# Attention core: four PSUM banks for row scores and two for key scores, where there were three and three

## The chip, the core and the metric

The kernel runs on one core of a Trainium2 chip. The metric is the device time of one execution in microseconds (us). The kernel before was run three times: 2832.25, 2832.31 and 2833.94 us, median 2832.31 us.

## What is computed

The reference is a Macaron block: half a transformer layer, a bidirectional Mamba layer, and half the same transformer layer again. The change lies in the attention of the transformer layer, which runs twice (prefixes f0 and f1 in the names). With B = 4 sequences, S = 1024 tokens, D = 128, 16 heads of 8, in 4 groups:

```
xr = rope(rms_norm(x))
Q = xr @ Wq;  K = xr @ Wk;  V = xr @ Wv
scores = einsum('bghsd,bgtd->bghst', Q, K) / sqrt(8)
mask = triu(-1e9, k=1)
attn = softmax(scores + mask, axis=-1)
out = einsum('bghst,bgtd->bghsd', attn, V)
h = x + out @ Wo
h = h + moe(rms_norm(h))          # 8 experts, the best 2 of each token
```

## The kernel before

Each half layer is a chain of phases with a barrier between them: `attn_prep` (norm, rope, Q, K and V), `attn_core`, `attn_out`, `moe`. All of the change is in `attn_core`, which is built twice, as f0c and f1c.

**Units and slots.** A unit is one sequence and one group of four heads: NUNIT = 16 units. Each unit has SLOTS = 36 slots: nine fills f = 0 to 8 (table P2, each a bank of 512 columns of the causal score triangle), and for each fill the four heads. The softmax needs the maximum of each row before the exponential, so scores are computed twice:

- *Row scores* (`pass1`, line 671): queries on the partitions, 48 rows of bf16 parts contracted. VectorE reads each bank and keeps the maximum (`reduce_fill`, lines 858 and 861, 16 plain reductions of a whole bank and some masked ones per unit). There are 576 such fills, and TensorE runs LEAD = 52 fills ahead of the slot it is in.
- *Key scores* (`pass2`, line 688): keys on the partitions, with the maximum subtracted inside the matmul. ScalarE takes the exponential of each bank into `probs` (line 835).
- *Values* (`values`, line 713): float32 matmuls of `probs` with V into `psO`, two banks, in halves of a fill. They follow the key scores by one or two fills.

**Order of TensorE.** TensorE's list is fixed by the loops from line 781 on. In every slot q it issues the key scores of q, then one row fill, and in most odd slots values after them. When a unit is complete, ScalarE copies `psO` to `oT` (line 841). That copy stands in ScalarE's list behind the exponential of slot 4 and ahead of that of slot 5. The values of fill 0, which overwrite `psO`, stand in TensorE's list behind slot 7 and wait for the copy (semaphore `s_ev`, line 710). Turned banks of the last unit are made at slots 9 and 29 (line 731), the maxima are turned at slot 24 (line 723), stored to HBM and loaded back as rows of `QS` before the next unit starts.

**PSUM.** Eight banks: `psO` has two; `ps1` is a ring of ROWS = 3 for row fills and every other short-lived result (turned maxima, turned units, the output projection and the router); `ps2` is a ring of three for key scores. The two waits that keep the rings safe are the ones to follow:

```
                if n >= ROWS:
                    await_turn(pe, n - ROWS)
                bank = ps1[n % ROWS]
...
                if n >= 3:
                    pe.wait_ge(s_ex, n - 2)
                bank = ps2[n % 3]
```

The first makes row fill n wait until turn n-3 of the ring was read, by VectorE in nearly all cases. The second makes key scores n wait until exponential n-3 has ended.

In the text below K4 is the key scores of slot 4 of a unit, R4 the row fill that is issued in slot 4, E4 the exponential of slot 4, and V0 the values of fill 0.

Of the kernel before, what the change touches and what calls it, by code (L numbers as in the profile page):

```python
# [7 lines left out]
ACT = mybir.ActivationFunctionType  # L8
# [6 lines left out]
P = 128  # L15
NB, S, D = 4, 1024, 128
TB = S // P
# [8 lines left out]
BANK = 512  # L26
# [366 lines left out]
def attn_core(nc, net, pre, prepare):  # L393
# [6 lines left out]
    s_p1f, s_p1r, s_p2f, s_ex = sem("rows_scored"), sem("rows_read"), sem("keys_scored"), sem("exp_done")  # L400
# [11 lines left out]
    PAIR = 2 * len(P1)  # L412

    LEAD, FIRST, TURN_O, TURN_M, TURN_P = 52, 40, 9, 24, 29
    ROWS, MROWS = 3, 2 * 2 * TB
    with ExitStack() as ctx:
        sb = lambda n, s, d=F32: ctx.enter_context(nc.sbuf_tensor(pre + n, s, d))
        pb = lambda n, s, d=F32: ctx.enter_context(nc.psum_tensor(pre + n, s, d))
        probs = sb("probs", [P, HPG, 3, BANK])
# [17 lines left out]
            raw, parts = sb("raw", [P, 2, NW, FF]), sb("parts", [P, 2, NW, 2, FF], F32R)  # L437
            zero = sb("zero", [P, 4, RW])
        ps1 = [pb(f"ps1_{k}", [P, BANK]) for k in range(ROWS)]
        ps2 = [pb(f"ps2_{k}", [P, BANK]) for k in range(3)]  # L440
        psO = pb("psO", [P, S])
        block = ctx.enter_context(nc.Block())

# [19 lines left out]
        def steps(u, q):  # L463

            out = []
            for b in range(NB):
                d = SLOTS * u + q - (NFILL - LEAD) - SINCE[b]
                out += [(b,) + step for step, at in AT.items() if at == d]
            return out
# [52 lines left out]
        def diagonals(*fills):  # L522

            return sum(s0 == j * P for f in fills for j, s0, _, _ in P2[f])

        @block.gpsimd
        def _(pool):
# [46 lines left out]
            for u in range(NROUND):  # L574
                for f in range(NF):
                    for b, i in sends(u, f):
                        send(b, i)
                    for q in range(HPG * f, HPG * f + HPG):
                        for b, step, *_ in steps(u, q):
                            if step == "power":  # L580
                                power(b)
                    if u >= NUNIT:
                        continue
                    if f == 4 and u + 1 < NUNIT:
                        split_maxima(u + 1)
                    if prepare and f in (1, 3) and u < NE * NW // 2:
                        split_expert(2 * u + (f == 3))
                    for j, s0, _, c in P2[f]:
                        if s0 == j * P:

                            pool.wait_ge(s_ex, SLOTS * u + HPG * (f + 1))
                            tile = probs[:, :, f % 3, c:c + P]
                            pool.affine_select(out=tile, in_=tile, compare_op=ALU.is_ge, fill=0.0, base=0,  # L593
                                               pattern=[[0, HPG], [1, P]], channel_multiplier=-1).then_inc(s_mk, 1)
# [62 lines left out]
        def _(pe):  # L657
# [17 lines left out]
            def pass2(u, f, hu):  # L675

                g = u % GROUPS
                k = 2 * g + hu // 2
                r = 64 * (hu % 2)
                n = SLOTS * u + HPG * f + hu  # L680
                if f == 0 and hu == 0:
                    pe.wait_ge(s_nml[u % 2], 64 * (u // 2 + 1))
                if n >= 3:
                    pe.wait_ge(s_ex, n - 2)
                bank = ps2[n % 3]
                for j, s0, s1, c in P2[f]:

                    ins = pe.matmul(bank[:, c:c + s1 - s0], KS[r:r + 64, g, j * P:(j + 1) * P],  # L688
                                    QS[r:r + 64, k, s0:s1], start=True, stop=True)
                ins.then_inc(s_p2f, 1)  # L690
# [90 lines left out]
            for u in range(NROUND):  # L781
                for q in range(SLOTS):
                    if q == TURN_M and u + 1 < NUNIT:
                        turn_maxima(u + 1)
                    if q == TURN_O and 1 <= u <= NUNIT:
                        turn_unit(u - 1, 0)
                    if q == TURN_P and 1 <= u <= NUNIT:
                        turn_unit(u - 1, 1)
                    for step in steps(u, q):
                        route(*step)  # L790
                    if u < NUNIT:
                        pass2(u, q // HPG, q % HPG)
                    if fill_at(u, q) < NFILL:
                        pass1(fill_at(u, q))
                    if q % HPG == 1 and q > 2 * HPG and u < NUNIT:
                        if halves(q // HPG - 2)[1]:
                            values(u, q // HPG - 2, 1)
                    if q % HPG == HPG - 1:
                        if q > HPG and u < NUNIT:
                            values(u, q // HPG - 1, 0)  # L800
                        elif q < HPG and 1 <= u <= NUNIT:
                            values(u - 1, NF - 1, 0)
                            values(u - 1, NF - 1, 1)
                    if q == SLOTS - 1 and u < NUNIT:
                        values(u, NF - 2, 1)

        @block.scalar
        def _(act):
            def route(b, step, *half):

                if step == "exp":
                    act.wait_ge(s_lgm, b + 1)
                    act.activation(ex[:, :, :], lm[:, :, :], ACT.Exp).then_inc(s_e, 1)
                if step not in BY_ACT:
                    return
                n, h = number[(b, step) + half], half[0]
                act.wait_ge(s_p1f, n + 1)
                if step == "A":
                    if b:
                        act.wait_ge(s_p1f, number[b - 1, "H", h] + 1)  # L820
                    out = aoT[:, h * BANK:(h + 1) * BANK]
                else:
                    out = net.yT[:, b * S + h * BANK:b * S + (h + 1) * BANK]
                act.activation(out, ps1[n % ROWS][:, :], ACT.Copy).then_inc(s_p1a, 1)

            for u in range(NROUND):
                for q in range(SLOTS):
                    f, hu = divmod(q, HPG)
                    if u < NUNIT:
                        n = SLOTS * u + q  # L830
                        if hu == 0 and NF * u + f >= 3:
                            act.wait_ge(s_pvf, NF * u + f - 2)
                        act.wait_ge(s_p2f, n + 1)
                        w = sum(s1 - s0 for _, s0, s1, _ in P2[f])
                        act.activation(probs[:, hu, f % 3, 0:w], ps2[n % 3][:, 0:w], ACT.Exp,  # L835
                                       scale=DK ** -0.5).then_inc(s_ex, 1)
                    if q == HPG and 1 <= u <= NUNIT:
                        act.wait_ge(s_pvf, NF * u)
                        if u >= 2:
                            act.wait_ge(s_p1f, number["unit", u - 2, 1] + 1)  # L840
                        act.activation(oT[:, :], psO[:, :], ACT.Copy).then_inc(s_ev, 1)  # L841
                    for step in steps(u, q):
                        route(*step)
# [1153 lines left out]
def program(nc, x, d, out):  # L1997
    with ExitStack() as ctx:
# [34 lines left out]
        for k in range(2):  # L2033
# [5 lines left out]
            with ExitStack() as layer:  # L2039
                net.s_ld = [layer.enter_context(nc.semaphore(f"f{k}_stacks_loaded{g}")) for g in range(GROUPS)]  # L2040
                net.QS = layer.enter_context(nc.sbuf_tensor(f"f{k}_QS", [P, HEADS // 2, S], BF16))
                net.KS = layer.enter_context(nc.sbuf_tensor(f"f{k}_KS", [P, GROUPS, S], BF16))
                for n in ("cos", "sin"):
                    net.w[n] = layer.enter_context(nc.sbuf_tensor(f"f{k}_{n}", [P, TB, D // 2], F32))
                net.VA = layer.enter_context(nc.sbuf_tensor(f"f{k}_VA", [P, NT, GROUPS, VW], F32))
                phase(attn_prep, f"f{k}p_")
                phase(attn_core, f"f{k}c_", k == 0)
# [82 lines left out]
```

## Time and profile before

| | us |
|---|---|
| median of three runs | 2832.31 |
| the profiled execution | 2831.7 |
| its span, first to last instruction | 2829.9 |
| TensorE matmuls busy | 2290.9 (81%) |
| VectorE busy | 2258.8 (80%) |
| ScalarE busy | 1579.3 (56%) |
| GpSimd busy | 1439.4 (51%) |

The profile is one execution, so the sum of a prediction is made against 2831.7 us. In the rows, PE is TensorE, PEld its weight loads, DVE is VectorE, ACT is ScalarE and POOL is GpSimd. A number in brackets in a row is idle time of the engine just before the instruction, with the instruction that ended it. Matmuls are pipelined, so their durations overlap; starts are the safer reading. The first attention core runs from about 133 to 580 us of the span, the second from about 2055 to 2495 us.

### The profile page before, as it was taken

The numbers are of one execution on the slowest core, as the hardware profiler recorded it, in microseconds if no ns is written. First come the engines' busy times: TensorE is split into PE (matmuls) and PEld (weight loads), VectorE is DVE, ScalarE is ACT, GpSimd is POOL, SyncE is SP. The second block draws the span as 40 slices with busy tenths as digits, with TensorE's granted clock in tenths as the row PEclk, the third lists the DMA queues.
The fourth block names the chain that finished last, engine by engine and source line by source line (L and its number), as shares of the span: only waits on it lengthen the run. The fifth ranks groups of instructions, "written<-read, shape, count | busy, mean of one in ns | idle before, by whom it ended". The sixth has DMA issues, their size and how long they took to land. (4 is left out here: it accounts for less than half of the span.)

```text
span 2829.9 us, 37845 instructions
## 1 busy us (share of the span) xinstructions
PE 2290.9 (81%) x12282; PEld 1078.3 (38%) x12282; DVE 2258.8 (80%) x4784; ACT 1579.3 (56%) x2424; POOL 1439.4 (51%) x1148
## 2 busy tenths in 40 slices
PE   4699999845995598888888988776599999844995
PEld 2133333334883233333333333233133333433884
DVE  5698999644876399999999999956599999644875
ACT  4177777513663655647556656424277777612663
POOL 4133432263443189888998998863112222273443
PEclk9599999857997699999999999998599999857998
DMA  2454221015774055545555555520200000014774
GB/s 72 141 191 152 92 81 43 7 42 184 225 230 148 32 183 171 184 172 179 178 182 173 186 172 181 182 100 19 79 20 25 25 28 20 6 42 164 234 232 169
DMA packets 126644, 349.91 MB, mean 124 GB/s; under 512 B 33072, under 2 KB 42480, under 8 KB 119536
## 3 DMA queue, kind: packets, MB, share of 16 engines
q1 hardware_dynamic: 115216, 324.14, 34.2%
q0 software_dynamic: 9984, 20.99, 2.0%
q10 hardware_dynamic: 1248, 2.36, 0.3%
q8 instruction: 99, 1.62, 0.2%
q14 instruction: 97, 0.79, 0.1%
HBM read 284.24 MB, written 63.18 MB: 123 GB/s over the span
## 5 line engine op out<-in xcount | busy, mean ns | idle before, releaser
L1875 POOL TENSOR_TENSOR ms_hc<-ms_hs,ms_Cs 128x1024 f32<-128x1024 f32 x256 | 620.3, 2443 | 62.5 <-DVE ms_hs L1841 32.9
L1593 PE MATMUL ms_psY<-ms_hc,identf 128*128 128x512 f32 x1024 | 511.4, 623 | 39.4 <-POOL ms_hc L1875 38.5
L1841 DVE TENSOR_TENSOR_SCAN ms_hs<-ms_dA,ms_psB 128x1024 f32<-128x1024 f32 x208 | 475.5, 2286 | 8.2 <-ACT ms_dA L1757 1.0
L835 ACT ACTIVATE f0c_probs<-f0c_ps 128x512 f32<-128x512 f32 x576 | 311.1, 599 | 171.3 <-PE f0c_ps L688 168.7
L835 ACT ACTIVATE f1c_probs<-f1c_ps 128x512 f32<-128x512 f32 x576 | 311.2, 599 | 142.0 <-PE f1c_ps L688 139.4
L1757 ACT ACTIVATE ms_dA<-ms_delta,ms_negA 128x1024 f32<-128x1024 f32 x208 | 235.1, 1142 | 133.2 <-DVE ms_hs L1841 133.1
L1593 PEld LDWEIGHTS ms_psY<-ms_hc,identf 128*128 128x128 f32 x1024 | 194.3, 196 | 251.5 <-issue 147.8
L1835 DVE TENSOR_TENSOR ms_psB<-ms_psB,ms_du 128x1024 f32<-128x1024 f32 x208 | 252.1, 1212 | 4.3 <-PE ms_psB L1583 3.2
L671 PE MATMUL f0c_ps<-f_KS,f_QS 48*128 48x512 bf16 (+3 forms) x768 | 217.7, 351 | 28.3 <-PEq L2013 22.6
L671 PE MATMUL f1c_ps<-f_KS,f_QS 48*128 48x512 bf16 (+3 forms) x768 | 216.5, 348 | 27.7 <-PEq L2013 22.3
L858 DVE CUSTOM_DVE_ANT_0 f0c_masked<-f0c_ps,f0c_cmask 128x384 f32<-128x384 f32 (+3 forms) x512 | 215.6, 487 | 6.2 <-PE f0c_ps L671 4.7
L858 DVE CUSTOM_DVE_ANT_0 f1c_masked<-f1c_ps,f1c_cmask 128x384 f32<-128x384 f32 (+3 forms) x512 | 215.4, 487 | 1.5
L688 PE MATMUL f0c_ps<-f_QS,f_KS 64*128 64x512 bf16 (+3 forms) x768 | 188.0, 338 | 12.1 <-ACT f0c_probs L835 7.1
L1583 PE MATMUL ms_psB<-ms_bc,sel 96*128 96x512 bf16 x416 | 128.9, 392 | 83.5 <-DVE ms_hs L1841 81.6
L688 PE MATMUL f1c_ps<-f_QS,f_KS 64*128 64x512 bf16 (+3 forms) x768 | 186.8, 337 | 6.8 <-ACT f1c_probs L835 6.8
L713 PE MATMUL f0c_psO<-f0c_probs,f_VA 128*32 128x256 f32 (+3 forms) x2048 | 176.2, 428 | 9.2 <-ACT f0c_oT L841 7.6
L713 PE MATMUL f1c_psO<-f1c_probs,f_VA 128*32 128x256 f32 (+3 forms) x2048 | 175.4, 426 | 9.3 <-ACT f1c_oT L841 7.7
L861 DVE TENSOR_REDUCE f0c_mx<-f0c_ps 128x1 f32<-128x512 f32 x256 | 162.0, 682 | 14.1 <-PE f0c_ps L671 13.0
L861 DVE TENSOR_REDUCE f1c_mx<-f1c_ps 128x1 f32<-128x512 f32 x256 | 162.0, 682 | 11.7 <-PE f1c_ps L671 10.5
L1270 POOL DMA_INDIRECT sent_rows<-f1m_ys,f1m_home x92 | 88.7, 964 | 145.0 <-DVE f1m_ys L1313 124.0
L1270 POOL DMA_INDIRECT sent_rows<-f0m_ys,f0m_home x92 | 88.6, 964 | 145.1 <-DVE f0m_ys L1313 124.0
L593 POOL TENSOR_SCALAR_AFFINE_SELECT f0c_probs<-f0c_probs 128x512 f32<-128x512 f32 x128 | 79.4, 639 | 142.9 <-ACT f0c_probs L835 142.9
(423 smaller groups left out, 4479.2 us busy)
## 6 DMA issues: line engine op xcount, KB each, us to landing
ms_Cs<-c_rows SPq DMA_DIRECT2D x256, 512.0 KB, 4.4
f_experts<-expert_parts SPq DMA_DIRECT2D x46, 1536.0 KB, 7.5
ms_Bs<-c_rows SPq DMA_DIRECT2D x48, 512.0 KB, 3.8
token_rows<-f0c_zero SPq DMA_DIRECT2D x64, 272.0 KB, 3.5
f_tokens<-token_rows SPq DMA_DIRECT2D x46, 272.0 KB, 2.9
expert_parts<-f0c_parts SPq DMA_DIRECT2D x8, 1536.0 KB, 6.2
f_QS<-q_parts SPq DMA_DIRECT2D x128, 48.0 KB
f_QS<-q_parts SPq DMA_DIRECT2D x192, 32.0 KB
```

Source lines behind the costliest of these rows:

```text
L671: ins = pe.matmul(bank[:, c:c + t1 - t0], QS[r:r + QROWS, k, i * P:(i + 1) * P], KS[r:r + QROWS, g, t0:t1], start=True, stop=True)
L688: ins = pe.matmul(bank[:, c:c + s1 - s0], KS[r:r + 64, g, j * P:(j + 1) * P], QS[r:r + 64, k, s0:s1], start=True, stop=True)
L713: ins = pe.matmul(psO[32 * hu:32 * hu + VW, s0:s1], net.VA[:, b * TB + j, g, :], probs[:, hu, f % 3, c:c + s1 - s0], start=(j == 0), stop= ...
L835: act.activation(probs[:, hu, f % 3, 0:w], ps2[n % 3][:, 0:w], ACT.Exp, scale=DK ** -0.5).then_inc(s_ex, 1)
L858: ins = dve.tensor_tensor_reduce(masked[:, n % ROWS, c:c + w], ps1[n % ROWS][:, c:c + w], cmask[:, BANK - w:BANK], 1.0, -3.0e38, ALU.add, ...
L861: ins = dve.tensor_reduce(top, ps1[n % ROWS][:, c:c + w], AX_X, ALU.max)
L1270: pool.indirect_dma_start(out=net.sentd[:, :], out_offset=bass.IndirectOffsetOnAxis(ap=home[:, k, q:q + 1], axis=0), in_=ys[k][:, q, :], i ...
L1593: ins = pe.matmul(psY[:, hf], net.identf[:, :], hc[k % HCR][:, hf], start=(n == 0), stop=(n == NS - 1), skip_group_check=True)
L1757: act.activation(home[:, :], delta[c][:, :], ACT.Exp, scale=negA[:, c, n:n + 1]).then_inc(s_da, 1)
L1835: dve.tensor_tensor(psB[k % 2][:, :], psB[k % 2][:, :], du[:, :], ALU.mult).then_inc(s_bx, 1)
L1841: dve.tensor_tensor_scan(hs[k % HSR][:, way], decay[:, way], fed[:, way], 0.0, ALU.mult, ALU.add).then_inc(s_sc, 1)
L1875: pool.tensor_tensor(hc[k % HCR][:, :], hs[k % HSR][:, :], Cs[k % CR][:, :], ALU.mult).then_inc(s_hc, 1)
```

## The change

The ring `ps1` gets a fourth bank, and `ps2` falls from three banks to two. Row fill n now waits for turn n-4 in place of n-3, and key scores n wait for exponential n-2 in place of n-3. The SBUF buffer `masked`, which has one slot for each bank of `ps1`, grows from three slots to four. No instruction is added or removed, and no engine's list is reordered.

```diff
-    ROWS, MROWS = 3, 2 * 2 * TB
+    ROWS, KEYS, MROWS = 4, 2, 2 * 2 * TB
...
-        ps2 = [pb(f"ps2_{k}", [P, BANK]) for k in range(3)]
+        ps2 = [pb(f"ps2_{k}", [P, BANK]) for k in range(KEYS)]
...
-                if n >= 3:
-                    pe.wait_ge(s_ex, n - 2)
-                bank = ps2[n % 3]
+                if n >= KEYS:
+                    pe.wait_ge(s_ex, n - KEYS + 1)
+                bank = ps2[n % KEYS]
...
-                        act.activation(probs[:, hu, f % 3, 0:w], ps2[n % 3][:, 0:w], ACT.Exp,
+                        act.activation(probs[:, hu, f % 3, 0:w], ps2[n % KEYS][:, 0:w], ACT.Exp,
```

TensorE's list in slots 4 to 8 of unit 1, before. L688 are key scores, L671 row fills, and the four of L713 are V0:

```order
L688 MATMUL f0c_ps2_1<-f0_QS,f0_KS 128x512
L671 MATMUL f0c_ps1_1<-f0_KS,f0_QS 128x512
L688 MATMUL f0c_ps2_2<-f0_QS,f0_KS 128x512
L671 MATMUL f0c_ps1_2<-f0_KS,f0_QS 128x512
L688 MATMUL f0c_ps2_0<-f0_QS,f0_KS 128x512
L671 MATMUL f0c_ps1_0<-f0_KS,f0_QS 128x512
L688 MATMUL f0c_ps2_1<-f0_QS,f0_KS 128x512
L671 MATMUL f0c_ps1_1<-f0_KS,f0_QS 128x512
L713 MATMUL f0c_psO<-f0c_probs,f0_VA 32x512 x4
L688 MATMUL f0c_ps2_2<-f0_QS,f0_KS 128x512
L671 MATMUL f0c_ps1_2<-f0_KS,f0_QS 128x512
```

K7, the fourth L688 row, shares its bank with K4, the first. The same place with the change:

```order
L688 MATMUL f0c_ps2_0<-f0_QS,f0_KS 128x512
L671 MATMUL f0c_ps1_2<-f0_KS,f0_QS 128x512
L688 MATMUL f0c_ps2_1<-f0_QS,f0_KS 128x512
L671 MATMUL f0c_ps1_3<-f0_KS,f0_QS 128x512
L688 MATMUL f0c_ps2_0<-f0_QS,f0_KS 128x512
L671 MATMUL f0c_ps1_0<-f0_KS,f0_QS 128x512
L688 MATMUL f0c_ps2_1<-f0_QS,f0_KS 128x512
L671 MATMUL f0c_ps1_1<-f0_KS,f0_QS 128x512
L713 MATMUL f0c_psO<-f0c_probs,f0_VA 32x512 x4
L688 MATMUL f0c_ps2_0<-f0_QS,f0_KS 128x512
L671 MATMUL f0c_ps1_2<-f0_KS,f0_QS 128x512
```

The order is the same. K7 now shares its bank with K5, the second L688 row, and each row fill has the bank of the fill four turns ahead of it.

## Rows read from the trace of the kernel before

**Rows 1.** The page: busy tenths in 40 slices of 70.7 us, and TensorE's granted clock.
```profile
PE   4699999845995598888888988776599999844995
...
DVE  5698999644876399999999999956599999644875
...
PEclk9599999857997699999999999998599999857998
```

**Rows 2.** Windows: second core, steady part and its tail; columns are in the first line.
```profile
core 0: us, PE busy (x) PEld busy (x) DVE busy (x) ACT busy (x) POOL busy (x), PEclk, DMA share, GB/s
...
2054.70:2411.20 356.50, 340.83 (x3240) 118.57 (x3237) 342.75 (x1209) 281.50 (x517) 80.85 (x166) 0.99 0.08 23
2411.20:2495.00 83.80, 73.34 (x551) 34.13 (x551) 48.95 (x186) 46.39 (x86) 27.01 (x35) 0.80 0.03 10
```

**Rows 3.** Windows: one unit of the first core, slot 0 to slot 0, same columns.
```profile
395.60:421.02 25.42, 24.25 (x237) 8.53 (x233) 24.48 (x89) 20.14 (x37) 9.51 (x16) 1.00 0.24 88
```

**Rows 4.** Waits of DVE, second core up to 2425.3 us: total us, times, longest.
```profile
DVE f1c_mx L861 <- PE f1c_ps L671: 10.5, 15, 1.3
```

**Rows 5.** Timeline of ACT, slots 0 to 11 of that unit.
```profile
396.11 2.06 ACT L835 ACTIVATE f0c_probs<-f0c_ps 128x512 f32<-128x512 f32 x4 [0.56 <-PE f0c_ps L688]
398.87 0.60 ACT L835 ACTIVATE f0c_probs<-f0c_ps 128x512 f32<-128x512 f32 x1 [0.69 <-PE f0c_ps L688]
399.36 1.02 ACT L841 ACTIVATE f0c_oT<-f0c_psO 128x1024 f32<-128x1024 f32 x1
400.26 1.58 ACT L835 ACTIVATE f0c_probs<-f0c_ps 128x512 f32<-128x512 f32 x3
...
402.85 1.58 ACT L835 ACTIVATE f0c_probs<-f0c_ps 128x512 f32<-128x512 f32 x3 [0.25 <-PE f0c_ps L688]
```

**Rows 6.** Timeline of PE, slots 0 to 12 of that unit.
```profile
395.63 0.39 PE L688 MATMUL f0c_ps<-f_QS,f_KS 64*128 64x512 bf16 x1
...
397.38 1.07 PE L713 MATMUL f0c_psO<-f0c_probs,f_VA 128*32 128x384 f32 x16
398.38 0.39 PE L688 MATMUL f0c_ps<-f_QS,f_KS 64*128 64x512 bf16 x1
...
399.52 0.39 PE L688 MATMUL f0c_ps<-f_QS,f_KS 64*128 64x512 bf16 x1 [0.16 <-ACT f0c_probs L835]
399.59 0.39 PE L671 MATMUL f0c_ps<-f_KS,f_QS 48*128 48x512 bf16 x1
400.52 1.07 PE L713 MATMUL f0c_psO<-f0c_probs,f_VA 128*32 128x512 f32 x8 [0.55 <-ACT f0c_oT L841]
401.52 0.39 PE L688 MATMUL f0c_ps<-f_QS,f_KS 64*128 64x512 bf16 x1
...
402.95 0.38 PE L688 MATMUL f0c_ps<-f_QS,f_KS 64*128 64x512 bf16 x1
403.21 0.39 PE L671 MATMUL f0c_ps<-f_KS,f_QS 48*128 48x512 bf16 x1
403.53 1.06 PE L713 MATMUL f0c_psO<-f0c_probs,f_VA 128*32 128x512 f32 x8
404.53 0.39 PE L688 MATMUL f0c_ps<-f_QS,f_KS 64*128 64x512 bf16 x1
```

**Rows 7.** Timeline of DVE, slots 4 to 8 of that unit.
```profile
398.84 2.48 DVE L861 TENSOR_REDUCE f0c_mx<-f0c_ps 128x1 f32<-128x512 f32 x4
401.98 0.69 DVE L861 TENSOR_REDUCE f0c_mx<-f0c_ps 128x1 f32<-128x512 f32 x1 [0.66 <-PE f0c_ps L671]
```

**Rows 8.** Timeline of ACT, slot 4 of the next unit.
```profile
424.78 1.02 ACT L841 ACTIVATE f0c_oT<-f0c_psO 128x1024 f32<-128x1024 f32 x1
```

**Rows 9.** The copy of psO in the second core: duration ns min/median/max, first and last start.
```profile
L841 ACT ACTIVATE f1c_oT<-f1c_psO x16: 1017/1017/1025, 2084.5 to 2495.4; 128x1024 f32<-128x1024 f32 x16
```

**Rows 10.** Waits of the tail of the second core, 2411.2 to 2495 us.
```profile
PEld f1c_ps L688 <- ACT f1c_probs L835: 9.8, 18, 1.0
```

**Rows 11.** First core, longest wait of the unit at 241.7 us, and windows of 10 us.
```profile
PE f0c_ps L688 <- DMA f_QS<-max_parts: 3.2, 1, 3.2
```
```profile
235.00:245.00 10.00, 6.78 (x68) 2.43 (x70) 6.69 (x32) 5.11 (x10) 2.91 (x5) 0.77 0.08 25
```

## The prediction

> **What bounds the kernel now.** I read the page first for where the attention cores lie. Its slices show PE and DVE both at nine tenths from the third slice on, and again towards the end [rows 1]. Both busy shares cannot name the bound, so I read the windows next. In the steady part of the second core DVE is busy 342.75 of 356.5 us and ACT 281.5 [rows 2]; in one unit of the first core DVE is busy 24.48 of 25.42 us, ACT 20.14 [rows 3]. PE shows 24.25 there, but its durations overlap, so that is no proof of a full engine. DVE is the engine that sets the pace as long as row fills last, and PE feeds it. So the question of every change here is how often DVE finds no finished bank.
>
> The waits of DVE answer it: 10.5 us in 15 times in the whole second core, about one a unit [rows 4]. The timeline shows the place. DVE reads R4 to R7 in one run from 398.84 to 401.32 and then waits 0.66 us for R8 [rows 7]. PE is late with R8 because V0 stands ahead of it and waits 0.55 us for the copy of psO; V0 starts at 400.52 and slot 8 at 401.52, 1.00 later [rows 6]. The copy is on ACT from 399.36, and E5 comes only behind it, at 400.26 [rows 5]. The pattern has a period of 25.42 us: the copy starts at 399.36 and again at 424.78 [rows 5, 8]. The second core fits it: from the first copy at 2084.5 [rows 9], thirteen such periods end at 2415.0, about where its steady part ends.
>
> **The change, part by part.** No instruction is added, so the whole effect is in when things start. I work in steady units with these steps: a released PE instruction starts 0.05 after the end of the exponential (E4 ends at 398.87 + 0.60 = 399.47, K7 starts at 399.52 [rows 5, 6]); an exponential starts 0.48 after its K when ACT is idle (395.63 to 396.11), and 0.49 after the one before it when it is not ((1.58 - 0.60) / 2) [rows 5, 6]; DVE starts 0.46 after a row fill's start (401.52 to 401.98) [rows 6, 7]; values start 0.32 after the last row fill (403.21 to 403.53) and the next slot 1.00 after them if they are wide [rows 6].
>
> *Term A, slots 4 to 8.* Now K7 waits for E5 in place of E4, and E5 sits behind the copy. It ends at 400.26 + 0.60 = 400.86, so K7 and R7 start at 400.91 in place of 399.52 and 399.59. V0 starts at 401.23, later than the copy asks for, and slot 8 at 402.23 in place of 401.52: **+0.71**. K6 also waits, for E4, until 399.52, which DVE does not feel, since it reads R6 at about 400.04 (third of the four in the run [rows 7]). It runs dry at R7 (400.91 + 0.46 = 401.37, wanted at 400.64) and again at R8 (402.69 in place of 401.98). The fourth row bank cannot help: R7 and R8 stand behind K7 in PE's list, so a free bank is of no use to them.
>
> *Term B, slots 0 to 4.* From K0 (395.63) to K4 (398.38) it takes 2.75 now [rows 6]. With two banks K2 waits for E0, which ends 0.48 + 0.60 after K0, and K3 for E1, which ends at 0.48 + 0.49 + 0.60 = 1.57. K3 starts at 1.62, the values at 1.94, K4 at 2.94: **+0.19**. DVE has no reserve there: it starts R4 at 398.84, 0.46 after K4 [rows 7].
>
> *Term C, slots 8 to 12.* K9 is held back by the turned unit, and E9 starts at 402.85 and ends at 403.45 [rows 5]. K11 waits for it: 403.50 in place of 402.95, R11 at 403.50 in place of 403.21, the values at 403.82, slot 12 at 404.82 in place of 404.53: +0.29 for DVE. In the rest of the unit only narrower values follow, and PE catches up. DVE idles 25.42 - 24.48 = 0.94 us in a unit, of which 0.66 is the one wait; the other 0.28 is in short gaps [rows 3, 7]. Where DVE is late, it closes them; I take most of them to lie behind slot 12. I carry **+0.08**; the bounds are 0 and 0.29.
>
> *The fourth row bank.* Its gain is where PE waits for DVE at a row fill, such as the 0.26 between K11 and R11. Those waits cost nothing while DVE is busy, and they mostly turn into waits for exponentials one instruction earlier. I take 0 in the sum. The bounds are 0 and the 0.28 of short gaps, which is already used in term C.
>
> *Sum of the steady units.* 0.71 + 0.19 + 0.08 = 0.98 a unit. The copy inside a stretch with row fills occurs in units 1 to 14, since 576 fills less 52 end in slot 20 of unit 14. That is 14 units in each of two cores: 28 x 0.98 = **27.4 us**.
>
> *First unit and tail.* Unit 0 has no copy, so only B and C act: at most 0.5 a core. After the last row fill the second core needs 83.8 us more, with DVE busy 48.95 and the clock at 0.80 [rows 2]. That stretch is the router's chain of small steps across engines, and key scores fill its holes. PE weight loads wait for exponentials there 9.8 us in 18 times [rows 10]. With two banks I take +1 us a core. The bounds are -2 (the chain's turns get a fourth bank) and +5 (half of the 9.8 again). Together **+3 us**.
>
> The sum is 2831.7 + 27.4 + 3 = **2862 us**. The profiled execution lies 0.6 below the median, so no correction is needed. It is slower by 1.07%. About 0.2%, or 5.7 us, is what a measurement of this kernel can tell from no change.
>
> **The rivals.**
>
> *Faster: the row ring was the shortage.* The same gap of 0.66 us stands in each of 28 units on the engine that should be full [rows 3, 4, 7]. If a fourth bank let DVE have one more fill in hand there (one takes about 0.6 us, four in 2.48), the gap would close: 28 x 0.66 = 18 us, 2813 us. For it speaks that DVE is the bound. Against it speaks that the wait ends with R8 held behind V0, not with a bank. The Trainium skill, page Perfetto Trace Analysis, section Optimization Strategy, says that a gap which repeats on the engine that should be saturated can mean too little SBUF or PSUM for the next tile. By that rule the fourth bank would be the cure, and the time this rival's. I give it 0.07.
>
> *No difference.* PE would have to be about 0.7 us further ahead of DVE when the copy comes, so that term A falls on work already queued. Four banks hold one more fill of 0.6 us, just about that. But in term B, right before the copy, PE comes to slot 4 with DVE already waiting. Then 2827 to 2837 us. I give it 0.05.
>
> *Slower by more: the clock.* Where a unit waited 3.2 us for its maxima, the granted clock of that stretch was 0.77 of the higher level of 2.4 GHz [rows 11]. In a steady unit it is 1.00 [rows 3]. The change puts 1.4 us between K6 and K7, where PE waited 0.55 us at V0. If that lowered the clock for a part of each unit, wide values, which take 1.07 us, would take up to twice as long, and three of them stand in slots 3 to 11. Half of that, 1.6 us a unit, gives 28 x 1.6 = 45 us more: 2907 us. Nothing in the steady rows shows a clock that falls after a microsecond. I give it 0.04.
>
> **How the numbers follow.** The forecast has 0.84: slower by 0.98 a unit. Its own range comes from the bounds. The low end keeps term A at 0.5 (PE partly ahead) and nothing else, with -2 for each tail: 28 x 0.5 - 4 = 10, 2842 us. The high end takes A, B and C in full, 1.19 a unit, 33 us, and +5 and +0.5 for each tail and first unit: 44, 2876 us. The range of 2842 to 2876 leaves out the three rivals, 0.16 together, and little else. Faster by over 0.2% has 0.07, within it 0.05, slower 0.88.
>
> **What would show it.** In the profile after: a unit of about 26.4 us between two copies of psO; at slots 4 to 8 DVE waits twice, about 0.7 each, and K7 starts 0.05 after E5 and not after E4; K11 0.05 after E9; waits of row fills for DVE nearly gone, waits of key scores for exponentials grown; the granted clock still 1.00 in steady units. The forecast is wrong if the copy still repeats every 25.4 us, or if DVE's waits a unit fall below 0.66; term A alone is wrong if V0 still starts right behind the copy.

## The result, and the profile after

| | before | with the change |
|---|---|---|
| median, first comparison | 2832.28 us (4 runs, 2831.95 to 2833.94) | 2863.69 us (4 runs, 2856.39 to 2874.33) |
| median, second comparison | 2826.68 us (9 runs, 2819.32 to 2836.24) | 2860.64 us (5 runs, 2856.41 to 2869.74) |
| the profiled execution | 2831.7 us | 2863.14 us |

The ratio is 1.0116 with a 95% interval of 1.0091 to 1.0142 in the first comparison, and 1.0132 (1.0111 to 1.0153) in the second. The change makes the kernel slower by 1.2 to 1.3%. The forecast was 2862 us. In the first comparison the times with the change scatter over 18 us and those before over 2; in the second they scatter over 13 and 17, so a wider scatter is not shown for the change.

The page after, busy tenths and the granted clock, beside [rows 1]:

```profile
PE   4688888853996588888988988776588888854995
...
DVE  5688988743876399999999999956599999643875
...
PEclk9599999966998689999999999998599999966998
```

PE lost a tenth in most slices of the attention cores, DVE in some of the first core. Now one plain unit of the second core after, which stands beside [rows 3]:

```profile
core 0: us, PE busy (x) PEld busy (x) DVE busy (x) ACT busy (x) POOL busy (x), PEclk, DMA share, GB/s
2207.80:2234.20 26.40, 22.71 (x237) 7.47 (x233) 24.40 (x87) 20.61 (x37) 5.79 (x13) 1.00 0.09 25
```

DVE has the same 24.4 us of work, and the unit is a microsecond longer. The waits of DVE in that unit, where there was one of 0.7 us before:

```profile
DVE f1c_mx L861 <- PE f1c_ps L671: 1.5, 3, 0.7
DVE f1c_masked L858 <- PE f1c_ps L671: 0.3, 1, 0.3
```

The timeline of PE in slots 0 to 12 of it stands beside [rows 6]:

```profile
2207.77 0.39 PE L688 MATMUL f1c_ps<-f_QS,f_KS 64*128 64x512 bf16 x1
...
2208.90 0.39 PE L688 MATMUL f1c_ps<-f_QS,f_KS 64*128 64x512 bf16 x1 [0.53 <-ACT f1c_probs L835]
...
2210.71 0.39 PE L688 MATMUL f1c_ps<-f_QS,f_KS 64*128 64x512 bf16 x1
...
2211.85 0.39 PE L688 MATMUL f1c_ps<-f_QS,f_KS 64*128 64x512 bf16 x1 [0.53 <-ACT f1c_probs L835]
...
2213.25 0.39 PE L688 MATMUL f1c_ps<-f_QS,f_KS 64*128 64x512 bf16 x1 [1.01 <-ACT f1c_probs L835]
...
2213.57 1.06 PE L713 MATMUL f1c_psO<-f1c_probs,f_VA 128*32 128x512 f32 x8
2214.57 0.39 PE L688 MATMUL f1c_ps<-f_QS,f_KS 64*128 64x512 bf16 x1
...
2216.56 0.39 PE L688 MATMUL f1c_ps<-f_QS,f_KS 64*128 64x512 bf16 x1 [0.46 <-ACT f1c_probs L835]
...
2217.87 0.39 PE L688 MATMUL f1c_ps<-f_QS,f_KS 64*128 64x512 bf16 x1
...
2225.61 0.33 PE L688 MATMUL f1c_ps<-f_QS,f_KS 64*128 64x384 bf16 x1
```

These are K0, K2, K4, K6, K7, V0, K8, K11, K12 and K24. K2, K6, K7 and K11 now start at the end of a wait for an exponential. ACT's timeline gives the cause of the longest, as in [rows 5]:

```profile
2211.20 0.60 ACT L835 ACTIVATE f1c_probs<-f1c_ps 128x512 f32<-128x512 f32 x1 [0.79 <-PE f1c_ps L688]
2211.69 1.02 ACT L841 ACTIVATE f1c_oT<-f1c_psO 128x1024 f32<-128x1024 f32 x1
2212.59 1.68 ACT L835 ACTIVATE f1c_probs<-f1c_ps 128x512 f32<-128x512 f32 x3
```

E5 starts at 2212.59 behind the copy and ends 0.6 later, and K7 starts at 2213.25, 0.06 after that. DVE's timeline beside [rows 7] shows what follows:

```profile
2211.17 1.89 DVE L861 TENSOR_REDUCE f1c_mx<-f1c_ps 128x1 f32<-128x512 f32 x3 [0.25 <-PE f1c_ps L671]
2213.71 0.69 DVE L861 TENSOR_REDUCE f1c_mx<-f1c_ps 128x1 f32<-128x512 f32 x1 [0.65 <-PE f1c_ps L671]
2215.03 0.69 DVE L861 TENSOR_REDUCE f1c_mx<-f1c_ps 128x1 f32<-128x512 f32 x1 [0.63 <-PE f1c_ps L671]
...
2218.33 0.69 DVE L858 CUSTOM_DVE_ANT_0 f1c_masked<-f1c_ps,f1c_cmask 128x512 f32<-128x512 f32 x1 [0.33 <-PE f1c_ps L671]
```

Four gaps, before R4, R7, R8 and R12, where there was one before R8.

The first core has something more. In the unit that starts at 382.3 us, PE's timeline reads:

```profile
387.75 0.39 PE L688 MATMUL f0c_ps<-f_QS,f_KS 64*128 64x512 bf16 x1 [1.01 <-ACT f0c_probs L835]
...
388.07 1.91 PE L713 MATMUL f0c_psO<-f0c_probs,f_VA 128*32 128x512 f32 x8
389.92 0.60 PE L688 MATMUL f0c_ps<-f_QS,f_KS 64*128 64x512 bf16 x1
```

V0 takes 1.91 us in place of 1.07. The windows of this unit, of the next, and of two microseconds behind V0's start show the clock:

```profile
382.30:410.30 28.00, 24.30 (x239) 7.78 (x237) 24.56 (x87) 20.61 (x37) 9.49 (x17) 0.94 0.17 53
410.30:436.70 26.40, 22.72 (x236) 7.46 (x234) 24.40 (x87) 20.61 (x37) 9.45 (x17) 1.00 0.23 85
389.00:391.00 2.00, 2.00 (x13) 0.65 (x6) 0.41 (x1) 0.39 (x1) 0.41 (x1) 0.50 0.18 50
```

The granted clock fell from its level of 2.4 GHz to 1.2 GHz (0.50 in the third window) for a short stretch right behind the wait at K7, and came back. Of the thirteen intervals from the first copy of psO to the fourteenth, six are of this kind in the first core and none in the second. Each is 1.3 to 1.5 us longer than 26.45. Two others of the first core, of 27.11 and 31.89 us, hold the units that wait for their maxima, as 28.22 and 30.10 did before. The copies of both cores stand beside [rows 9]:

```profile
L841 ACT ACTIVATE f0c_oT<-f0c_psO x16: 1018/1018/1023, 164.1 to 601.3; 128x1024 f32<-128x1024 f32 x16
L841 ACT ACTIVATE f1c_oT<-f1c_psO x16: 1018/1018/1023, 2105.9 to 2526.5; 128x1024 f32<-128x1024 f32 x16
```

### The profile page after: what moved, and what is told of

It is laid out like the page before. It is cut to its first block and busy times, and to the rows that moved or that the text cites. A ratio compares the mean times of both kernels' runs of the same rounds, so it can differ in the third digit from the quotient of the medians.

```text
span 2861.4 us, 37845 instructions
## 1 busy us (share of the span) xinstructions
PE 2262.7 (79%) x12282; PEld 1052.2 (37%) x12282; DVE 2260.7 (79%) x4784; ACT 1593.4 (56%) x2424; POOL 1438.0 (50%) x1148
## 5 line engine op out<-in xcount | busy, mean ns | idle before, releaser
L835 ACT ACTIVATE f0c_probs<-f0c_ps 128x512 f32<-128x512 f32 x576 | 318.4, 596 | 183.8 <-PE f0c_ps L688 182.6
L835 ACT ACTIVATE f1c_probs<-f1c_ps 128x512 f32<-128x512 f32 x576 | 318.2, 596 | 144.4 <-PE f1c_ps L688 143.6
L688 PE MATMUL f0c_ps<-f_QS,f_KS 64*128 64x512 bf16 (+3 forms) x768 | 207.9, 343 | 57.4 <-ACT f0c_probs L835 45.1
L688 PE MATMUL f1c_ps<-f_QS,f_KS 64*128 64x512 bf16 (+3 forms) x768 | 202.9, 335 | 54.2 <-ACT f1c_probs L835 46.0
L671 PE MATMUL f0c_ps<-f_KS,f_QS 48*128 48x512 bf16 (+3 forms) x768 | 219.0, 355 | 24.6 <-PEq L2013 21.7
L671 PE MATMUL f1c_ps<-f_KS,f_QS 48*128 48x512 bf16 (+3 forms) x768 | 214.4, 348 | 25.1 <-PEq L2013 22.5
L1583 PE MATMUL ms_psB<-ms_bc,sel 96*128 96x512 bf16 x416 | 130.8, 397 | 80.1 <-DVE ms_hs L1841 78.3
L713 PE MATMUL f0c_psO<-f0c_probs,f_VA 128*32 128x256 f32 (+3 forms) x2048 | 180.4, 437 | 1.2 <-POOL f0c_probs L593 1.2
L713 PE MATMUL f1c_psO<-f1c_probs,f_VA 128*32 128x256 f32 (+3 forms) x2048 | 174.3, 424 | 1.2 <-POOL f1c_probs L593 1.2
```

What stands on the lines that cost most here:

```text
L671: ins = pe.matmul(bank[:, c:c + t1 - t0], QS[r:r + QROWS, k, i * P:(i + 1) * P], KS[r:r + QROWS, g, t0:t1], start=True, stop=True)
L713: ins = pe.matmul(psO[32 * hu:32 * hu + VW, s0:s1], net.VA[:, b * TB + j, g, :], probs[:, hu, f % 3, c:c + s1 - s0], start=(j == 0), stop= ...
L835: act.activation(probs[:, hu, f % 3, 0:w], ps2[n % KEYS][:, 0:w], ACT.Exp, scale=DK ** -0.5).then_inc(s_ex, 1)
```

## The experiments

All kernels ran beside the kernel before. It had a median of 2827.97 us (17 runs) in the first four comparisons and 2826.68 us (9 runs) in the others.

**Two key banks, three row banks.** One bank of PSUM is left unused.

```diff
-    ROWS, KEYS, MROWS = 4, 2, 2 * 2 * TB
+    ROWS, KEYS, MROWS = 3, 2, 2 * 2 * TB
```

> The key ring keeps two banks, and the row ring goes back to three; one bank of PSUM is unused. Theory (the loss is the key ring's alone, and the fourth row bank gives nothing in the steady units, since the row fills that DVE misses stand behind key scores in PE's list): a steady unit of the second core takes 26.4 to 26.6 us as with the change (26.45), K7 starts 0.05 after E5, and the time is the change's, 2855 to 2872 us. Rival (the fourth row bank earns something and hides part of the loss of the key ring): without it a unit takes 27.0 us or more, and the time is 2878 us or more.

Measured: 2879.9 us, ratio 1.0187 (1.0171 to 1.0203). Of the two expectations the rival comes nearer: it said 27.0 us a unit or more, and 2878 us or more. Plain and long units of its second core, by windows:

```profile
2183.80:2210.80 27.00, 23.39 (x239) 7.91 (x237) 24.79 (x89) 20.61 (x37) 5.91 (x13) 1.00 0.08 25
2210.80:2239.30 28.50, 24.81 (x239) 8.06 (x237) 24.85 (x87) 20.61 (x37) 5.87 (x13) 0.94 0.08 24
```

A plain unit takes 26.95 us, not 26.45. So the key ring alone costs 1.53 us a unit, and the fourth row bank gives 0.50 back. The timeline says where. K12 and K24 of this kernel:

```profile
2222.42 0.39 PE L688 MATMUL f1c_ps<-f_QS,f_KS 64*128 64x512 bf16 x1
...
2229.07 0.39 PE L688 MATMUL f1c_ps<-f_QS,f_KS 64*128 64x512 bf16 x1
2229.36 0.39 PE L671 MATMUL f1c_ps<-f_KS,f_QS 48*128 48x512 bf16 x1
...
2230.44 0.33 PE L688 MATMUL f1c_ps<-f_QS,f_KS 64*128 64x384 bf16 x1
```

From K12 to K24 it takes 8.02 us, with the fourth bank 2225.61 - 2217.87 = 7.74. With three banks R23 waits 0.29 behind K23 for DVE to free its bank; with four it does not. The rest of the gain, 0.22, lies between K24 and the next K0. The waits agree: in the plain unit above PE's weight loads of row fills wait for DVE 0.3 and 0.2 us, and in the plain unit with the fourth bank they do not. DVE's own waits for row fills are 1.8 us in four times in both, so the 0.50 shows in PE's starts and not in them. Before slot 12 the two kernels agree within 0.01 us, so there the fourth bank gives nothing, as the theory had it. This is its worth beside two key banks; beside three it would take a ninth bank, and was not run. The long units occur here in the second core too, so they do not belong to the first.

**Four key banks, two row banks.**

```diff
-    ROWS, KEYS, MROWS = 4, 2, 2 * 2 * TB
+    ROWS, KEYS, MROWS = 2, 4, 2 * 2 * TB
```

> The split the other way: two banks for row scores, four for key scores. It asks what a bank of the row ring is worth below three. Theory: with two banks a row fill waits until DVE has read the fill two turns before, so after each narrow values step (0.57 us) DVE has nothing left for about 0.2 us, after each wide one for 0.6 us; 14 and 4 of these in a unit make 5 us, a unit of 30.4 us, and 2970 us in all (2920 to 3020). Key scores then hardly wait for exponentials. Rival (the two rings are alike, one bank less costs about the same in either): 26.5 us a unit, 2862 us.

Measured: 2928.01 us, ratio 1.0357 (1.0333 to 1.038); one unit by windows:

```profile
2303.00:2331.50 28.50, 26.98 (x237) 8.90 (x233) 25.17 (x88) 20.23 (x37) 5.89 (x14) 1.00 0.08 24
```

The unit takes 28.48 us, 3.06 more than before, not 5. The direction was right and the size too high: DVE's waits in that unit are 3.0 us in seven times, fewer than the eighteen I counted. A bank less in the row ring costs twice as much as a bank less in the key ring (1.53), as far as the runs go: here the key ring had a fourth bank, whose own worth was not measured.

**The change with the copy of psO in two halves.** The first half copies the bank that V0 overwrites and stands behind E4, the second behind E6. The waits of V0, V1 and of the turned halves of a unit are changed to match.

```diff
-                    if q == HPG and 1 <= u <= NUNIT:
+                    if q in (HPG, HPG + 2) and 1 <= u <= NUNIT:
+                        h = int(q > HPG)
...
-                        act.activation(oT[:, :], psO[:, :], ACT.Copy).then_inc(s_ev, 1)
+                        act.activation(oT[:, h * BANK:(h + 1) * BANK], psO[:, h * BANK:(h + 1) * BANK], ACT.Copy).then_inc(s_ev, 1)
```

> The change, with ScalarE's copy of psO cut in two halves of one bank each: the first stays behind E4, the second goes behind E6. V0 overwrites only the first bank. Theory (term A is E5 standing behind a copy of 1.02 us): a half takes about 0.60, with 0.49 to the next start, so E5 starts 0.98 after E4 in place of 1.39, K7 and with it slot 8 come 0.41 earlier, and a steady unit takes 26.05 us in place of 26.45; 28 times that is 11 us, and with fewer falls of the clock in the first core: 2840 to 2853 us. Rival (the copy is not what holds K7; the two key banks alone do): 26.45 a unit, 2855 to 2870 us.

Measured: 2841.68 us (8 runs), ratio 1.0049 (1.0033 to 1.0066). ACT's and PE's timelines in slots 4 to 8:

```profile
2214.61 0.60 ACT L835 ACTIVATE f1c_probs<-f1c_ps 128x512 f32<-128x512 f32 x1 [0.79 <-PE f1c_ps L688]
2215.10 0.59 ACT L842 ACTIVATE f1c_oT<-f1c_psO 128x512 f32<-128x512 f32 x1
2215.58 1.09 ACT L835 ACTIVATE f1c_probs<-f1c_ps 128x512 f32<-128x512 f32 x2
```

```profile
2216.24 0.39 PE L688 MATMUL f1c_ps<-f_QS,f_KS 64*128 64x512 bf16 x1 [0.59 <-ACT f1c_probs L835]
```

E5 comes 0.97 after E4 in place of 1.39, K7 waits 0.59 in place of 1.01, and a plain unit takes 26.03 us (expected 26.05). In this profile the steady units show no fall of the clock behind K7. Two units of its second core take 26.3 us at a granted clock of 1.00, one of them with 0.27 more between K0 and K4; the cause of that is open.

**The kernel before with the same halves.**

> The kernel before, three banks in each ring, with the same halved copy. Theory: V0 waits only for the first half, and starts 1.2 after E4 in place of 1.65; DVE's wait at slot 8 falls from 0.66 to about 0.2, a steady unit takes 24.97 us in place of 25.42, and the time is 2832 - 28 x 0.45 = 2820 us (2814 to 2826). Rival (DVE's wait moves to another place of the unit, since PE gets ahead nowhere): 25.4 a unit and 2830 to 2834 us.

Measured: 2817.69 us (10 runs), ratio 0.9964 (0.995 to 0.9979). It beats both kernels. DVE's gap before R8, 0.66 in [rows 7], is now 0.23, and a unit takes 25.00 us by the windows (expected 24.97). DVE's timeline and the window:

```profile
2204.53 0.69 DVE L862 TENSOR_REDUCE f1c_mx<-f1c_ps 128x1 f32<-128x512 f32 x1 [0.23 <-PE f1c_ps L671]
...
2173.60:2198.60 25.00, 24.27 (x237) 8.60 (x233) 24.50 (x88) 20.10 (x38) 5.84 (x12) 1.00 0.09 26
```

**Two key banks with work in the gap.** Three row banks and two key banks, and four matmuls into the free bank between R6 and K7. Nobody reads their result.

```diff
+                if u and HPG * f + hu == 7:
+                    for _ in range(4):
+                        pe.matmul(spare[:, :], KS[r:r + 64, g, 0:P], QS[r:r + 64, k, 0:BANK], start=True, stop=True)
```

> Three row banks and two key banks, and in the free eighth bank four matmuls of 512 columns that nobody reads, on TensorE between R6 and K7, where it otherwise waits about 1 us for E5. Theory (the units of 28.5 us in the run with three and two are those in which the granted clock falls after that wait, and V0 then takes 1.8 us in place of 1.07): with work in the gap no such unit is left in the steady part of either core, all take 26.95, and the seven or so long units less make the time 2865 to 2873 us, with a smaller spread. Rival (the clock falls for another reason, such as the DMA or GpSimd's work in the first core): long units stay, and the time is 2878 to 2886 us.

Measured: 2873.0 us, ratio 1.0163 (1.0148 to 1.0178). PE's timeline in the second core:

```profile
2214.60 1.02 PE L686 MATMUL f1c_spare<-f_QS,f_KS 64*128 64x512 bf16 x4
2215.78 0.39 PE L692 MATMUL f1c_ps<-f_QS,f_KS 64*128 64x512 bf16 x1
```

and the window over the thirteen intervals from its first copy to its fourteenth:

```profile
2106.40:2456.80 350.40, 314.76 (x3081) 106.14 (x3081) 321.56 (x1119) 267.81 (x482) 75.91 (x156) 1.00 0.08 24
```

350.4 / 13 = 26.95 a unit, with the clock at 1.00 throughout. In the run with three and two, three of thirteen intervals of the second core took 28.5. In the first core only the three intervals around units whose maxima were late are longer (27.17, 31.21 and 29.24 us). Extra work that moves no other start, K7 included (1.41 after K6, 1.40 without it), took the long units out of the steady part of this profile. The ratio fell from 1.0187 to 1.0163, but the two intervals overlap (1.0171 to 1.0203, and 1.0148 to 1.0178), so the time alone does not show the gain. The smaller spread that was expected did not come: it is 6.5 us in both kernels.

**The change once more.**

> The change itself once more, for its spread and a second profile. Theory (two shares: 1.03 us a unit that every run has, and 1.5 us in each unit in which the clock falls, which is chance): the plain units of both cores take 26.45 us again; the number of units of about 28 us differs from the first profile (seven in the first core, none in the second), and the times spread by 10 us or more, around 2860. Rival (the long units belong to the first core, which also prepares the experts): they stand in the same units of the first core again, and none in the second.

Measured: 2860.64 us, ratio 1.0132 (1.0111 to 1.0153). A long unit now stands in the second core:

```profile
2093.80:2122.40 28.60, 25.50 (x239) 7.79 (x237) 24.67 (x87) 20.65 (x37) 5.85 (x13) 0.88 0.08 24
2122.40:2148.80 26.40, 22.72 (x237) 7.49 (x233) 24.43 (x87) 20.61 (x37) 5.82 (x13) 1.00 0.09 26
```

The plain intervals are 26.45 again. The first core has two long ones this time (27.99 and 27.83), not counting those that wait for maxima; counted in the same way the first profile had six, not the seven that the expectation says. So where the clock falls differs from run to run, and the rival, the same units again and none in the second core, fell. The falls must add to the scatter of the times, but do not explain it: the two kernels with halved copies, whose profiles show no fall behind K7, scatter over 18 us (2832.62 to 2850.65) and 13 us (2809.79 to 2823.19).

**A bank of its own for K7.** Three row banks, two key banks, and the free bank for slot 7 alone, without a wait.

```diff
-                if n >= KEYS:
+                if n >= KEYS and HPG * f + hu != 7:
                     pe.wait_ge(s_ex, n - KEYS + 1)
-                bank = ps2[n % KEYS]
+                bank = key_bank(n)
...
+        def key_bank(n):
+            return spare if n % SLOTS == 7 else ps2[n % KEYS]
```

> Three row banks, two key banks, and the free eighth bank as a bank of K7 alone, which then waits for no exponential. Theory (term A is K7 behind E5 and nothing else): from K4 to K8 it takes 3.14 us again in place of 3.86, a plain unit takes 26.23 in place of 26.95, and since the wait of 1 us is gone the clock does not fall in steady units: 2880 - 28 x 0.72 - 10 = 2850 us (2845 to 2857). Rival (K8 or K9 now wait for their exponentials instead): K4 to K8 stays above 3.5 us, and the time is 2865 us or more.

Measured: 2846.83 us, ratio 1.0076 (1.0059 to 1.0093). PE's timeline from K6 to K8, and two copies of psO in ACT's:

```profile
2222.64 0.39 PE L692 MATMUL f1c_ps<-f_QS,f_KS 64*128 64x512 bf16 x1 [0.53 <-ACT f1c_probs L839]
...
2222.87 0.38 PE L692 MATMUL f1c_spare<-f_QS,f_KS 64*128 64x512 bf16 x1
2223.64 1.06 PE L717 MATMUL f1c_psO<-f1c_probs,f_VA 128*32 128x512 f32 x8 [0.40 <-ACT f1c_oT L845]
2224.64 0.39 PE L692 MATMUL f1c_ps<-f_QS,f_KS 64*128 64x512 bf16 x1
```

```profile
2222.48 1.02 ACT L845 ACTIVATE f1c_oT<-f1c_psO 128x1024 f32<-128x1024 f32 x1
2248.72 1.02 ACT L845 ACTIVATE f1c_oT<-f1c_psO 128x1024 f32<-128x1024 f32 x1
```

K7 starts 0.23 after K6 in place of 1.40, V0 waits for the copy again, K4 to K8 takes 3.13 us as it did before the change (3.14), and the period is 26.24: 0.72 less than the 26.96 from copy to copy with three row and two key banks. This is term A measured by itself.

## Why the prediction was right, point by point

| term, us a unit | predicted | measured | from |
|---|---|---|---|
| A, K4 to K8 | +0.71 | +0.72 | 3.86 (2210.71 to 2214.57) against 3.14 [rows 6] |
| B, K0 to K4 | +0.19 | +0.19 | 2.94 against 2.75 |
| C, K8 to K12 | +0.29 | +0.29 | 3.30 against 3.01 |
| C, given back later in the unit | -0.21 | -0.17 | the rest of 26.45 |
| a plain unit | +0.98 | +1.03 | 26.45 against 25.42 |
| 28 units | +27.4 | +28.8 | |

- *What bounds the kernel* held. DVE's work in a unit did not change (24.48 and 24.40 us), and what the unit grew by is in DVE's waits, 0.7 us before and 1.8 after.
- *Terms A, B and C* held to 0.01 us in the profile. A was also taken away by itself (the own bank) and cut by half a copy, and both times the unit shrank as worked out.
- *The fourth row bank* was mis-sized, and so was its counterpart. I took 0. With two key banks it gives 0.50 us a unit (26.95 against 26.45), 14 us in all. It did not show in the sum, because a loss was missing too: with three row banks the two key banks cost another 0.33 between K24 and K0 of the next unit (1.53 - 0.72 - 0.19 - 0.29), all of it behind K32, and PE does not catch up by itself. The +0.08 of term C was thus near the truth (0.29 + 0.33 - 0.50 = 0.12) by two sizes that the prediction had at nothing, which is luck. What I put down as PE catching up after term C is in truth the fourth bank's work (with three row banks K12 to K0 of the next unit is not shorter than before, but 0.33 longer). The sentence that waits for DVE "mostly turn into waits for exponentials" holds up to slot 12 and not behind it.
- *First unit and tail* was too low for the first unit and wrong in sign for the tail. The first unit was to cost at most 0.5 us a core. From the first key scores to the first copy it cost 0.6 in the second core and 1.8 in the first, where the granted clock of the stretch is 0.79 in place of 0.86. From the fourteenth copy to the last it took 80.5 us before in the second core (2414.9 to 2495.4) and 76.8 after (2449.8 to 2526.5); in the first core 79.5 and 78.4. That is 4.8 us less where the sum had 2 more. In the two other profiles with a fourth row bank it takes 76.5 to 78.3, in the three with three row and two key banks 80.0 to 82.4. So the fourth bank, in the router's chain, whose turns use that ring, is a candidate. It is not shown, because the granted clock goes the same way: it is 0.85 to 0.87 in all tails with a fourth row bank, and 0.79 to 0.83 in those before and with three row and two key banks. The kernel before with halved copies has no fourth row bank, and its two tails follow the clock too: 74.8 us at 0.86 and 79.0 at 0.83. Whether the ring or the clock shortened the tail stays open. The windows of the tail in the second core with the change and in the first core of that kernel:

```profile
2449.80:2526.50 76.70, 65.55 (x521) 29.93 (x521) 45.27 (x168) 44.52 (x82) 25.30 (x32) 0.87 0.03 11
...
494.70:569.40 74.70, 63.41 (x519) 29.65 (x519) 45.38 (x168) 43.82 (x84) 25.05 (x32) 0.86 0.04 11
```

- *The clock rival* was half right. I gave it 0.04 as a thing that happens in every unit, at 1.6 us each. It happens in some units, in other ones from run to run, at 1.3 to 1.5 us each: six in the first profile, which makes 8.8 us of its 31.5. These 8.8 us were not in the sum, and the tails came out 6.8 below what the sum had for them, so the two nearly cancel. The mechanism of the forecast and its price per unit were right, and the closeness of 2862 to 2863.69 is partly luck.
- *The faster rival* fell: the kernel became slower, and DVE's gap before R8 stayed (0.63). The rule that a repeated gap on the full engine can mean too little PSUM (the Trainium skill, Perfetto Trace Analysis, Optimization Strategy) did point at PSUM, but not at the ring whose reader had the gap: that gap was behind a copy on ScalarE, and a shorter copy cut it from 0.66 to 0.23.

The balance of the two profiled executions: from the first copy to the fourteenth the first core is 20.8 us longer and the second 13.4, together 34.2. Of these, 26.8 are the plain growth (26 x 1.03) and 8.8 the falls of the clock, less 1.4 that units of the first core with late maxima hid. From the first key scores to the first copy the cores are 1.8 and 0.6 longer, and the tails 4.8 shorter. That makes 31.8; the spans differ by 31.5.

## What to carry to other kernels

What a bank less in a ring costs is decided at a few places and not by an average. Here one place took 0.72 of the 1.53 us that the key ring lost in a unit, and three smaller ones the rest. Look for the longest foreign instruction between two reads of the ring (here a copy of 1.02 us between two exponentials), and for what stands behind the blocked writer in its own in-order queue. Before moving a bank from one ring to another, ask what the repeated gap on the full engine is waiting for; here a copy cut in two, with its first half freeing just the bank that is needed first, did what no split of the banks did.

## What was not expected of the hardware

Behind a wait of TensorE of 1.01 us, once a unit, the granted clock fell to its lower level in some of the units, though TensorE was matmul-busy for 22.7 us of 26.4. In the unit shown above V0 behind it took 1.91 us in place of 1.07, in a long unit with three row and two key banks 1.82; in the long unit of the second core in the repeated run V0 was still at full speed, and the values after it took 1.94. With the wait at 0.59 us (halved copy), gone (a bank of its own for K7) or filled with matmuls, the profiles show no such fall behind K7. There is one profile of each, and with the change 6 and 3 of 26 intervals had a fall, with three row and two key banks 5. So that the wait brings the falls is well supported; why it does so in some units and not in others is open. In the kernel before, with a wait of 0.55 us at V0, it did not occur at that place either.
